# A mixture-of-experts stage on one core: pairs of token and expert sorted without padding, steps of 96 sorted rows, results scattered inside the loop

## The chip, the cores and the metric

One core of one Trainium2 chip runs the whole program. The metric is the device time of one execution in microseconds (us), the median of several runs. The engines are called PE (TensorE matmul, PEld its weight loads), DVE (VectorE), ACT (ScalarE), POOL (GpSimd) and SP (SyncE, which here only issues DMAs); PEq is the sequencer that feeds TensorE.

## What is computed

The input is 2 x 512 tokens of 256 numbers, all in float32. A transformer layer follows: attention with a gated linear unit and a layer norm (unchanged by this edit), and then a mixture of 32 experts, of which each token takes 4, beside one shared expert:

```
x = _layernorm(x + attention(x))                  # 1024 tokens x 256
scores = sqrt(softplus(flat @ router_w.T))        # 1024 x 32
_, idx = top_k(scores + expert_bias, 4)
topv = topv / (topv.sum(-1) + 1e-20)
def _clamped_swiglu(x, wg, wu, wd):               # wg, wu: 128 x 256; wd: 256 x 128
    g = clip(x @ wg.T, -7, 7); u = clip(x @ wu.T, -7, 7)
    return silu(g) * u @ wd.T
out = sum over the 4 chosen experts of topv * _clamped_swiglu(flat, expert)
out = out + _clamped_swiglu(flat, shared expert)
x = _layernorm(x + flat + out)
```

(The last line is short for x plus the layer's output, normed.) There are 1024 x 4 = 4096 pairs of a token and an expert.

## The kernel before

Precision comes from splitting. Each float32 operand of an expert matmul is kept as two float16 parts, high and low, and a product takes three float16 matmuls: high x high, high x low, low x high. The helper `three` (line 383) issues them. The weights of 32 experts and of the shared one, 768 columns each, stay in SBUF as `w_hi` and `w_lo`; they are loaded through a ring of three (SP), scaled and split by ACT (line 1046) and DVE (line 643) during attention.

After attention and the router (to about 107 us) the program counts, with one-hot matmuls on TensorE, how many pairs each expert has (`rank_mm`), and lays the pairs out in **slots**: 64 tiles of 128 rows, each tile belonging to one expert, the last tile of an expert padded. DVE works out each expert's count of tiles, the expert of each tile (`te_row`) and each pair's position (`count_tiles`, `tile_experts`, `find_slots`, `list_operands`, lines 834 to 872). A product of one-hots (`token_list_mm`, line 557) turns positions into `token`, the list of row numbers.

Then the **slot loop** runs 64 times, in Fori loops unrolled by 8 on TensorE and by 4 on DVE and ACT. For slot m:

- POOL gathers 128 token rows from DRAM by an indirect DMA (line 349), up to 8 ahead.
- TensorE turns them (two float32 transposes, line 497), ACT and DVE write the high and low parts (lines 1188 and 884).
- TensorE multiplies: rows stationary, weights moving, 256 columns each, 6 matmuls for gate and up. The weights' place depends on the slot's expert, so it is an address held in a register of TensorE's sequencer: `w[:, bass.ds(e + c * 2 * I, D)]`, where `e` comes from `te_row` by `weights_of` (line 580, one load of 12 values every 8 slots).
- DVE clips (line 890), ACT applies silu (line 1192), DVE multiplies (line 900), TensorE turns the product (line 507), ACT and DVE split it (lines 1196 and 895), and TensorE multiplies by the down weights: 3 matmuls of 256 columns.
- ACT copies the result out (line 1203), SP stores it (line 325) to the slot's rows in DRAM.

The stages of several slots are interleaved in program order (turn two slots ahead, down four behind), and every engine works through its list in order. Afterwards 8 tiles of the shared expert run through the same steps with static addresses. When all slots are stored, POOL gathers, for each of 8 token tiles and 4 choices, 128 result rows (line 360, 32 indirect DMAs). DVE adds them up with their shares (line 991), takes the norm's statistics (lines 1018, 1019, 1000 to 1006), ACT writes the normed tile (line 1235) and SP stores it.

Of the kernel before, what the change touches and what calls it, by code (L numbers as in the profile page):

```python
# [2 lines left out]

# [3 lines left out]
F32 = mybir.dt.float32  # L7
F16 = mybir.dt.float16
I32 = mybir.dt.int32
# [14 lines left out]
SLOTS = 64  # L24
# [4 lines left out]
AHEAD = 8  # L29
# [26 lines left out]
def attn_moe_program(nc, x, consts, small, rbias, expand, project, router, experts, out):  # L56
    x1_dram = nc.dram_tensor("x1_rows", [B * S, D], F32)
    y_dram = nc.dram_tensor("slot_rows", [SLOTS * P, D], F32)

    with ExitStack() as ctx:  # L60
# [11 lines left out]
        w_in = sb("w_in", [P, RING, WE])  # L72
# [3 lines left out]
        ex_w = sb("ex_w", [P, DC, NEXP])  # L76
        pj_w = sb("pj_w", [P, 2 * DC, D])
        rt_w = sb("rt_w", [P, DC, E])
        x_sb = sb("x_sb", [P, T, D])
        z_sb = sb("z_sb", [P, T, D])  # L80
        x1 = z_sb
        hT = sb("hT", [P, DC, B * S])
        x1T = hT
        qT = sb("qT", [QK, B * S])
        kT = sb("kT", [QK, B * S])
        locT = sb("locT", [P, DC, B * S])
        val = sb("val", [P, T, D])
        gl = sb("gl", [P, 2, S])
        gv = sb("gv", [P, 2, D])
        bmat = sb("bmat", [P, S])  # L90
        s_sb = gl
        p_sb = sb("p_sb", [P, 2, S])
        pT = sb("pT", [P, S])
        aT = sb("aT", [P, 2, D])
# [9 lines left out]
        lg = sb("lg", [P, T, E])  # L104
        ra = sb("ra", [P, T, E])
        re_ = sb("re_", [P, T, E])
        rb = sb("rb", [P, T, E])
        rc = sb("rc", [P, T, E])
        score = sb("score", [P, T, E])
        sel = sb("sel", [P, T, E])  # L110
# [10 lines left out]
        ntd = sb("ntd", [E, E])  # L121
        ntcol = sb("ntcol", [E, 1])
        base = sb("base", [P, E])
        ends = sb("ends", [P, E])
        posb = sb("posb", [P, T, E])
# [5 lines left out]
        te_row = sb("te_row", [1, SLOTS], I32)  # L131
        token = sb("token", [P, SLOTS], I32)
        beyond = sb("beyond", [P, SLOTS])

        ohr = ex_w[:, :, :].rearrange("p c n -> p (c n)")[:, 0:T * K * P // 2].bitcast(F16).rearrange("p (r n) -> p r n", n=T * K)
        idt = gl[:, :, :].rearrange("p a n -> p (a n)").bitcast(F16).rearrange("p (s n) -> p s n", n=T * K)


        xg = val
        y_sb = hT[:, 0, :].rearrange("p (a n) -> p a n", a=4)  # L140
        xT = hT[:, 1, :].bitcast(F16).rearrange("p (a n) -> p a n", a=4)
        work = x_sb[:, :, :].rearrange("p t d -> p (t d)")

        def ring(at, count, width):
            return work[:, at:at + count * width].rearrange("p (a n) -> p a n", a=count)

        gu, sg, hh = ring(0, 2, 2 * I), ring(4 * I, 2, I), ring(6 * I, 2, I)
        hTs = work[:, 8 * I:8 * I + 4 * P].bitcast(F16).rearrange("p (a n) -> p a n", a=4)
        shared = locT[:, :, :].rearrange("p c (t d) -> p (c t) d", d=D)

# [68 lines left out]
        tile1h_ready = sem("tile1h_ready")  # L219
        idt_ready = sem("idt_ready")  # L220
# [12 lines left out]
        ht_done = sem("ht_done")  # L233
# [3 lines left out]
        y_ready = sem("y_ready")  # L237
        y_stored = [sem(f"y_stored{n}") for n in range(4)]
        yg_in = [sem(f"yg_in{t}") for t in range(T - 1)]
        yg_last = [sem(f"yg_last{k}") for k in range(K)]  # L240
# [29 lines left out]
        x1_rows = x1_dram.ap().rearrange("(t p) d -> t p d", p=P)  # L270
        y_rows = y_dram.ap()


        SLOT_RUN, SHARED_RUN = range(SLOTS), range(SLOTS, SLOTS + T)

        def among(tile, run):

            return not isinstance(tile, int) or tile in run

# [17 lines left out]
        def _(sp):  # L297
# [9 lines left out]
            sp.dma_start(rt_w[:, :, :], router).then_inc(ld_pj, 16)  # L307
            for e in range(RING):
                sp.dma_start(w_in[:, e, :], experts[:, e, :]).then_inc(ld_w[e], 16)
# [11 lines left out]
            with sp.Fori(0, SLOTS // 4) as n:  # L321
                for j in range(4):

                    sp.wait_ge(y_ready, 4 * n + (j + 1))
                    sp.dma_start(y_rows[bass.ds(n * (4 * P) + j * P, P), :], y_sb[:, j, :]).then_inc(y_stored[j], 16)
# [6 lines left out]
        @block.gpsimd  # L332
        def _(pool):

            pool.wait_ge(consts_ready, 1)
            pool.wait_ge(ex_done, 2 * JOBS)
            pool.tensor_copy(ohr[:, :, :], iota16.unsqueeze(2).to_broadcast([P, P, T * K])).then_inc(counted, 1)  # L337
            pool.wait_ge(exp_ready, T)
            pool.tensor_copy(idt[:, :, :], iota16[:, 0:SLOTS].unsqueeze(2).to_broadcast([P, SLOTS, T * K])).then_inc(counted, 1)

            pool.wait_ge(x1_stored, 16 * T)
            pool.wait_ge(token_ready, 1)


            for m in range(SLOTS):
                if m >= AHEAD:

                    pool.wait_ge(xt_done, m - AHEAD + 1)
                pool.indirect_dma_start(  # L349
                    xg[:, m % AHEAD, :], None, x1_dram.ap(),  # L350
                    bass.IndirectOffsetOnAxis(ap=token[:, m:m + 1], axis=0),
                    bounds_check=B * S - 1, oob_is_err=False).then_inc(gath[m % AHEAD], 16)

            pool.wait_ge(slots_ready, 1)
            for j in range(4):
                pool.wait_ge(y_stored[j], 16 * SLOTS // 4)
            for t in range(T):
                for k in range(K):
                    n = t * K + k
                    pool.indirect_dma_start(  # L360
                        yg[:, n, :], None, y_rows,
                        bass.IndirectOffsetOnAxis(ap=slot_i[:, n:n + 1], axis=0)).then_inc(yg_in[t] if t < T - 1 else yg_last[k], 16)

        @block.tensor
        def _(pe):
# [121 lines left out]
            XT, GU, HT, DN = (2, 7), (3, 4), (5, 6), (0, 1)  # L487

            def turn_rows(m, j, arrived):
                if isinstance(m, int) and m >= SLOTS:  # L490

                    rows = x1[:, m - SLOTS, :]
                else:
                    pe.wait_ge(gath[j % AHEAD], arrived)
                    rows = xg[:, j % AHEAD, :]
                for c in range(DC):
                    mm = pe.transpose(bank[XT[j % 2]][:, c * P:(c + 1) * P], rows[:, c * P:(c + 1) * P], ident)  # L497
                mm.then_inc(xt_done, 1)
# [10 lines left out]
            def down_mm(m, j, w):  # L509

                if isinstance(m, int) and m in SLOT_RUN[-2:]:
                    pe.wait_ge(y_ready, m - 1)
                if isinstance(m, int) and m in SHARED_RUN[-2:]:
                    pe.wait_ge(shared_ready, m - 1 - SLOTS)
                pe.wait_ge(ht_ready, m + 1)
                three(bank[DN[j % 2]][:, 0:D], [[hTs[:, j % 4, part * P:(part + 1) * P] for part in range(2)]],
                      w[DC:DC + 1]).then_inc(dn_done, 1)
# [20 lines left out]
            def starts_mm():  # L538
                pe.wait_ge(ntcol_ready, 1)

                pe.wait_ge(smax_ready, T)
                pe.matmul(bank[1][:, 0:2 * E], ntcol[:, :].to_broadcast([E, P]), cst[0:E, C_TRI:C_TRI + 2 * E],
                          start=True, stop=True).then_inc(start_done, 1)

            def tile_experts_mm():
                pe.wait_ge(te_ready, 1)
                pe.matmul(bank[1][0:1, 0:P], te_col[:, :], ident, start=True, stop=True).then_inc(ter_done, 1)

            def token_list_mm():
# [3 lines left out]

                for n in range(T * K):
                    if n % K == 0:
                        pe.wait_ge(idt_ready, n // K + 1)
                    mm = pe.matmul(bank[0][:, 0:SLOTS], ohr[:, :, n], idt[:, :, n],  # L557
                                   start=(n == 0), stop=(n == T * K - 1))
# [5 lines left out]
            tile_experts_mm()  # L564
            token_list_mm()
            pe.wait_ge(te_loaded, 1)

            pe.wait_ge(wlo_ready, EW)
            pe.wait_ge(at_ready, T)
            pe.wait_ge(r_dve, 6)  # L570
            pe.wait_ge(token_ready, 1)

            def parts_at(e):


                return [[w[:, bass.ds(e + c * 2 * I, D)] for w in (w_hi, w_lo)] for c in range(DC + 1)]

            def weights_of(first, m, back, count):

                _, es = nc.values_load_multi_w_load_instructions(  # L580
                    te_row[0:1, bass.ds(m - back, back + count)], engines=[mybir.EngineType.PE],
# [724 lines left out]
```

## Time and profile before

| | |
|---|---|
| median of 3 runs | 279.0 us (278.65 to 279.74) |
| the profiled execution's own time | 277.9 us |
| its span, first to last instruction | 276.0 us |
| mean granted TensorE clock | 0.843 of full speed |
| busy: PE, DVE, ACT, POOL | 67%, 75%, 56%, 37% |
| chain that ended last: PE, DVE, POOL, DMA, issue | 45%, 17%, 11%, 10%, 8% |

The shares are means over stages with different limits, so the stages have to be read apart: attention with the weights' splitting (0 to 107 us), making the token list (107 to 128), the slot loop (128 to 222), the shared tiles (222 to 238, with POOL's gathers of results beginning at 227), and the tail (to 276). "Issue" in the chain is time in which an engine waited for nothing that the profile shows. The two levels of TensorE's clock are 1.0 (2.4 GHz) and 0.5 (1.2 GHz).

### The profile page before, as it was taken

How to read it: one execution, taken by the hardware profiler on the slowest of the kernel's cores; microseconds unless marked ns; L12 is line 12 of the kernel's file. 1: busy time of each engine (PE TensorE's matmuls, PEld its weight loads, DVE VectorE, ACT ScalarE, POOL GpSimd, SP SyncE). 2: the span in 40 equal slices, each digit the busy share in tenths (PEclk: the TensorE clock that was granted, in tenths of full speed). 3: DMA queues.
4: the chain of work that ended last, by engine and by line, in shares of the span. 5: the costliest groups of instructions: out<-in, count | busy, mean ns of one | idle time of the engine just before them, and what ended most of it. 6: DMA issues, size and time to landing. Idle time of an engine off the chain costs nothing.

```text
span 276.0 us, 5346 instructions
## 1 busy us (share of the span) xinstructions
PE 185.5 (67%) x1316; PEld 143.5 (52%) x1317; DVE 206.3 (75%) x626; ACT 154.6 (56%) x449; POOL 101.3 (37%) x102
## 2 busy tenths in 40 slices
PE   0599972999978363066899889898899979300000
PEld 0344430678967242053788879797798857100000
DVE  2896678488898888932789788787888859875662
ACT  2697667357666420312778768787777765321222
POOL 0000031000020000017777777776762017777760
PEclk9999995599997757555999999999999999955555
DMA  6846664634655600003255564452322233344441
GB/s 199 336 167 214 184 215 119 171 113 125 174 160 146 219 19 0 1 0 97 62 147 158 172 178 131 148 155 91 105 85 95 97 116 96 100 123 138 119 123 63
DMA packets 23359, 35.62 MB, mean 129 GB/s; under 512 B 4901, under 2 KB 16302, under 8 KB 23344
## 3 DMA queue, kind: packets, MB, share of 16 engines
q1 hardware_dynamic: 18736, 27.03, 30.4%
q0 software_dynamic: 4608, 8.41, 11.4%
q8 instruction: 7, 0.11, 0.2%
q14 instruction: 8, 0.07, 0.1%
HBM read 29.12 MB, written 10.49 MB: 143 GB/s over the span
## 4 chain that ended last, share of the span: by engine, by line
PE 45%; DVE 17%; POOL 11%; DMA 10%; issue 8%; ACT 6%; POOLq 1%; SPq 0%; ACTq 0%; DVEq 0%
PE bank L383 22%; POOL w_hi L360 11%; DMA w_in<-in_experts 6%; PE bank L497 5%; PE bank L453 5%; DVE w_lo L643 4%; PE bank L439 3%; PE bank L507 3%; PE bank L418 2%; PE bank L557 2%; ACT w_hi L1046 1%; DMA x_sb<-in_x 1%; DMA w_hi<-slot_rows,slot_i 1%; ACT hT L1058 1%; DMA val<-x_rows,token 1%
## 5 line engine op out<-in xcount | busy, mean ns | idle before, releaser
L349 POOL DMA_INDIRECT val<-x_rows,token x64 | 64.0, 1001 | 64.1 <-DVE token L879 42.2
L383 PE MATMUL bank<-w_hi,hT 128*128 (+1 forms) x288 | 60.4, 277 | 1.1 <-DVE hT L884 0.8
L1188 ACT ACTIVATE hT<-bank 128x256 f16<-128x256 f32 x72 | 27.5, 384 | 29.8 <-PE bank L497 28.2
L360 POOL DMA_INDIRECT w_hi<-slot_rows,slot_i x32 | 31.5, 985 | 27.5 <-DMA slot_rows<-hT 18.0
L383 PE MATMUL bank<-w_lo,hT 128*128 (+1 forms) x144 | 39.8, 276 | 0.0
L643 DVE SCALAR_TENSOR_TENSOR w_lo<-w_in,w_hi 128x768 f16<-128x768 f32 x33 | 33.3, 1022 | 7.5 <-ACT w_hi L1046 7.4
L884 DVE TENSOR_TENSOR hT<-bank,hT 128x256 f16<-128x256 f32 x72 | 30.3, 421 | 7.8 <-ACT hT L1188 7.8
L383 PE MATMUL bank<-w_hi,x_sb 128*128 (+1 forms) x144 | 35.1, 273 | 0.6 <-DVE locT L940 0.3
L1046 ACT ACTIVATE w_hi<-w_in 128x768 f16<-128x768 f32 x33 | 27.5, 836 | 9.2 <-DMA w_in<-in_experts 8.9
L890 DVE TENSOR_SCALAR x_sb<-bank 128x256 f32<-128x256 f32 x72 | 30.0, 416 | 2.3 <-PE bank L383 1.5
L383 PEld LDWEIGHTS bank<-w_hi,hT 128*128 128x128 f16 x288 | 28.6, 99 | 5.1 <-DVE hT L884 1.1
L497 PE MATMUL bank<-cst,val 128*128 128x128 f32 x128 | 25.3, 280 | 5.1 <-DMA val<-x_rows,token 5.1
L900 DVE TENSOR_TENSOR x_sb<-x_sb 128x128 f32<-128x128 f32 x72 | 21.0, 292 | 9.9 <-ACT x_sb L1192 6.8
L507 PE MATMUL bank<-cst,x_sb 128*128 128x128 f32 x72 | 20.6, 286 | 8.0 <-issue 5.3
L1203 ACT ACTIVATE hT<-bank 128x256 f32<-128x256 f32 x64 | 24.5, 384 | 1.8 <-PE bank L383 1.2
L1192 ACT ACTIVATE x_sb<-x_sb 128x128 f32<-128x128 f32 x72 | 21.8, 303 | 3.0 <-DVE x_sb L890 2.9
L895 DVE TENSOR_TENSOR x_sb<-bank,x_sb 128x128 f16<-128x128 f32 x72 | 20.5, 285 | 3.6 <-ACT x_sb L1196 3.5
L1196 ACT ACTIVATE x_sb<-bank 128x128 f16<-128x128 f32 x72 | 19.4, 269 | 3.9 <-PE bank L507 3.7
L497 PEld LDWEIGHTS bank<-cst,val 128*128 128x128 f32 x128 | 16.4, 145 | 6.6 <-issue 4.8
L383 PE MATMUL bank<-w_lo,x_sb 128*128 (+1 forms) x72 | 19.6, 273 | 0.0
L1235 ACT ACTIVATE p_sb<-gl,nt,rs 128x256 f32<-128x256 f32 x8 | 4.8, 599 | 23.6 <-DVE nt L1006 23.6
L337 POOL COPY ex_w<-sc 128x4096 f16<-128x4096 f16 x1 | 3.6, 3593 | 38.6 <-PE bank L383 38.6
(146 smaller groups left out, 375.6 us busy)
## 6 DMA issues: line engine op xcount, KB each, us to landing
w_in<-in_experts SPq DMA_DIRECT2D x33, 384.0 KB, 3.5
slot_rows<-hT SPq DMA_DIRECT2D x64, 128.0 KB
x_sb<-in_x SPq DMA_DIRECT2D x2, 512.0 KB, 4.7
x_rows<-z_sb SPq DMA_DIRECT2D x8, 128.0 KB, 3.2
val<-x_rows,token POOLq DMA_INDIRECT x64, 2.8
out<-p_sb SPq DMA_DIRECT2D x8, 128.0 KB, 2.6
cst<-in_consts SPq DMA_DIRECT2D x1, 740.5 KB, 7.6
ex_w<-in_expand SPq DMA_DIRECT2D x1, 576.0 KB, 4.9
```

Source lines behind the costliest of these rows:

```text
L349: pool.indirect_dma_start(xg[:, m % AHEAD, :], None, x1_dram.ap(), bass.IndirectOffsetOnAxis(ap=token[:, m:m + 1], axis=0), bounds_check=B ...
L360: pool.indirect_dma_start(yg[:, n, :], None, y_rows, bass.IndirectOffsetOnAxis(ap=slot_i[:, n:n + 1], axis=0)).then_inc(yg_in[t] if t < T ...
L383: mm = pe.matmul(dst, lefts[c][a_], rights[c][b_], start=(c == 0 and a_ + b_ == 0), stop=(c == n - 1 and a_ == 1))
L497: mm = pe.transpose(bank[XT[j % 2]][:, c * P:(c + 1) * P], rows[:, c * P:(c + 1) * P], ident)
L507: pe.transpose(bank[HT[j % 2]][:, 0:P], hh[:, j % 2, :], ident).then_inc(ht_done, 1)
L643: dve.scalar_tensor_tensor(out=w_lo[:, cols], in0=w_in[:, e % RING, :], scalar=UP, in1=w_hi[:, cols], op0=ALU.mult, op1=ALU.subtract).then ...
L884: dve.tensor_tensor(xT[:, j % 4, D:2 * D], bank[(2, 7)[j % 2]][:, 0:D], xT[:, j % 4, 0:D], ALU.subtract).then_inc(xt_ready, 1)
L890: dve.tensor_scalar(gu[:, j % 2, :], bank[(3, 4)[j % 2]][:, 0:2 * I], ALPHA * UP, -ALPHA * UP, ALU.min, ALU.max).then_inc(clipped, 1)
L1046: act.activation(w_hi[:, e * WE:(e + 1) * WE], w_in[:, e % RING, :], ACT.Copy, scale=UP).then_inc(whi_ready, 1)
L1188: act.activation(xT[:, j % 4, 0:D], bank[(2, 7)[j % 2]][:, 0:D], ACT.Copy).then_inc(xth_ready, 1)
L1192: act.activation(sg[:, j % 2, :], gu[:, j % 2, 0:I], ACT.Silu, scale=1.0 / UP).then_inc(silu_ready, 1)
L1203: act.activation(y_sb[:, j % 4, :], bank[j % 2][:, 0:D], ACT.Copy, scale=1.0 / (UP * UP)).then_inc(y_ready, 1)
```

## The change

- **No padding.** The 4096 pairs are sorted by expert into 4096 rows, in 32 tiles of 128. POOL gathers 32 tiles instead of 64 (6 ahead). TensorE turns them two tiles at a time, and ACT and DVE keep their high and low parts, turned, in SBUF as `xd` (features on partitions, sorted rows along the free axis).
- **Steps.** A step is up to 96 sorted rows of one expert, at any first row. There are always 74 steps, worked in 37 pairs. The weights are now stationary and the rows moving: per step 12 matmuls for gate and up and 6 for down, each of 96 columns. Both operands have addresses from registers: `w_row` (where the expert's weights are) and `r_row` (the first row). The gated product comes out turned already, so line 507's transposes and their evictions go. A step past its expert's end computes rows that a later step overwrites.
- **Results turned back.** ACT puts each step's result into `yd` (turned, at the step's first row). Once rows can't change any more, TensorE turns them back two tiles at a time, DVE and ACT copy them out in turn, and POOL scatters each tile by an indirect DMA to the row of its token and choice: 32 scatters inside the loop, after its 32 gathers in POOL's order. Behind the loop SP loads each token tile's 4 x 128 result rows with one plain DMA of 512 KB, 8 in all, in place of POOL's 32 gathers.
- **Shared expert first**, as 4 units of 256 tokens, right behind the token list. Everything is unrolled; the loops are gone.
- Small: `tile_experts` is split into `step_experts` and `step_rows`; `homes` works out where each result goes; SP stores one constant row to DRAM ahead of the first expert weights; buffers share regions of SBUF.

The core of the diff (the work of TensorE, then DVE, ACT, POOL and SP; the loops of DVE and ACT are shortened to the order of their calls):

```diff
+W = 96
+STEPS = (ROWS + E * (W - 1)) // W
+PAIRS = STEPS // 2
+SHARED = T // 2
+UNITS = SHARED + PAIRS
-AHEAD = 8
+AHEAD = 6
...
+        def twos_needed(pair):
+            return min(TWOS, ceil((pair + 1) * 2 * W / (2 * P))) if pair >= 0 else 0
+        def twos_final(pair):
+            return max(0, (ROWS - W * (STEPS - 2 * (pair + 1))) // (2 * P)) if pair >= 0 else 0
...
-            def gate_up_mm(m, j, w):
-                pe.wait_ge(xt_ready, m + 1)
-                xs = [[xT[:, j % 4, (part * DC + c) * P:(part * DC + c + 1) * P] for part in range(2)] for c in range(DC)]
-                three(bank[GU[j % 2]][:, 0:2 * I], xs, w[0:DC]).then_inc(gu_done, 1)
-            def turn_h(m, j):
-                pe.wait_ge(hh_ready, m + 1)
-                pe.transpose(bank[HT[j % 2]][:, 0:P], hh[:, j % 2, :], ident).then_inc(ht_done, 1)
+            def weights_of(expert, j):
+                if isinstance(expert, int):
+                    return [w[:, expert * WE + j * P:expert * WE + (j + 1) * P] for w in (w_hi, w_lo)]
+                return [w[:, bass.ds(expert + j * P, P)] for w in (w_hi, w_lo)]
+            def gate_up_mm(u, experts, rows):
+                if u >= 2:
+                    pe.wait_ge(clipped, u - 1)
+                n = 2 * cols_of(u) // len(experts)
+                for half in range(2):
+                    for i, expert in enumerate(experts):
+                        dst = bank[GU[u % 2]][:, (half * len(experts) + i) * n:(half * len(experts) + i + 1) * n]
+                        mm = three(dst, [weights_of(expert, 2 * c + half) for c in range(DC)], rows[i])
+                mm.then_inc(gu_done, 1)
+            def down_mm(u, experts):
...
+                    for i, expert in enumerate(experts):
+                        for c in range(DC):
+                            at = (i * DC + c) * W
+                            mm = three(bank[DN[u % 2]][:, at:at + W], [weights_of(expert, 4 + c)],
+                                       [[hTs[:, u % 3, part, i * W:(i + 1) * W] for part in range(2)]])
...
+            for s in range(LAST_SLOT):
+                pair = s - SHARED
+                if s == 2:
+                    step_rows_mm()
+                    pe.wait_ge(te_loaded, 2)
+                if 0 <= pair < PAIRS and pair % BLOCK == 0:
+                    step_values(pair)
...
+                elif s < UNITS:
+                    gate_up_mm(s, rows_of[pair][0],
+                               [[[xd[:, part * DC + c, bass.ds(r, W)] for part in range(2)] for c in range(DC)]
+                                for r in rows_of[pair][1]])
+                for b in turned_back_in(s):
+                    turn_back(b, s)
+                for b in turned_in(s):
+                    turn_rows(b)
+                if 0 <= s - 2 < UNITS:
+                    down_mm(s - 2, rows_of[s - 2 - SHARED][0] if s - 2 >= SHARED else None)
...
+            for s in range(LAST_SLOT):                      # DVE
+                if s == 1:
+                    homes()
+                    chosen_scores(0)
+                if s == 2:
+                    step_rows()
+                    shares()
+                clip(s)
+                for b in turned_in(s - 1): low_rows(b)
+                low_h_of(s - 1)
+                gate_times_up(s)
+                shared_rows(s - 3)                          # of the shared units
+                take_back(b)                                # even blocks
...
+            for s in range(LAST_SLOT):                      # ACT
+                for b in turned_in(s - 1): high_rows(b)
+                silu(s)
+                put(s - 3, 0, rows_of[done][0])
+                take_back(b)                                # odd blocks
+                put(s - 3, 1, rows_of[done][1])
+                high_h_of(s)
...
+            for j in range(TILES):                          # POOL
+                pool.wait_ge(y_odd if j // 2 % 2 else y_even, j // 4 + 1)
+                pool.indirect_dma_start(
+                    y_dram.ap(), bass.IndirectOffsetOnAxis(ap=home[:, j:j + 1], axis=0),
+                    y_sb[:, j % 4, :], None).then_inc(homed[j % 4], 16)
...
+            for j in range(4):                              # SP
+                sp.wait_ge(homed[j], 16 * TILES // 4)
+            for t in range(T):
+                sp.dma_start(yg[:, t * K:(t + 1) * K, :], y_rows[t]).then_inc(yg_in[t], 16)
```

## Rows read from the trace of the kernel before

**Rows 1.** Busy time of each engine by stretch; then PEclk, DMA share, GB/s

```profile
core 0: us, PE busy (x) PEld busy (x) DVE busy (x) ACT busy (x) POOL busy (x), PEclk, DMA share, GB/s
107.00:120.00 13.00, 4.42 (x44) 3.63 (x42) 9.09 (x21) 3.29 (x8) 0.00 (x0) 0.51 0.00 1
128.00:222.00 94.00, 86.87 (x755) 75.94 (x756) 77.32 (x254) 71.43 (x252) 59.91 (x61) 0.98 0.40 124
222.00:238.00 16.00, 13.33 (x106) 9.96 (x106) 12.24 (x42) 9.21 (x29) 8.66 (x9) 1.00 0.34 107
238.00:276.00 38.00, 0.00 (x0) 0.00 (x0) 22.39 (x81) 8.04 (x24) 22.87 (x24) 0.53 0.39 111
```

**Rows 2.** The chain that ended last, slot loop: start us, us, what

```profile
152.51 0.33 PE bank L507
152.83 0.72 PE bank L383 x6
...
162.09 0.66 PE bank L383 x6
...
163.29 0.95 issue
164.24 0.32 PE bank L507
```

**Rows 3.** One line's instructions, L383, whole span; PEldq is the sequencer

```profile
L383 PEldq FUSED_REGOPS  x192: 42/46/51, 128.1 to 223.1; - x192
L383 PEldq ALU_OP  x192: 32/32/42, 128.4 to 223.2; - x192
```

**Rows 4.** The same view, 152.4 to 154.3, lines L383, L501, L515, L494

```profile
L383 PEldq FUSED_REGOPS  x6: 42/46/46, 152.6 to 154.2; - x6
...
L383 PEldq ALU_OP  x5: 32/32/32, 152.7 to 154.0; - x5
...
L501 PEldq ALU_OP  x2: 32/32/32, 152.5 to 153.6; - x2
...
L515 PEldq ALU_OP  x2: 32/32/32, 153.2 to 154.1; - x2
...
L494 PEldq FUSED_REGOPS  x1: 42/42/42, 153.1 to 153.1; - x1
```

**Rows 5.** The same view, L580: the loads of register values

```profile
L580 PEldq TENSOR_LOAD <-te_row x8: 786/1024/1080, 127.2 to 209.5; - x8
```

**Rows 6.** Groups of instructions by shape: xcount | busy us, mean ns | idle before

```profile
L349 POOL DMA_INDIRECT val<-x_rows,token x64 | 64.0, 1001 | 64.1 <-DVE token L879 42.2 <-issue 17.1 <-PE bank L497 4.8
...
L890 DVE TENSOR_SCALAR x_sb<-bank 128x256 f32<-128x256 f32 x72 | 30.0, 416 | 2.3 <-PE bank L383 1.5
...
L900 DVE TENSOR_TENSOR x_sb<-x_sb 128x128 f32<-128x128 f32 x72 | 21.0, 292 | 9.9 <-ACT x_sb L1192 6.8
...
L658 DVE TENSOR_TENSOR w_lo<-hT,w_hi 128x512 f16<-128x512 f32 x4 | 2.8, 693 | 1.1 <-ACT w_hi L1060 1.0
```

**Rows 7.** Timeline of DVE and PE while the token list is made: start us, us

```profile
107.72 0.19 DVE L834 TENSOR_SCALAR ntile_i<-bank 128x32 int32<-128x32 f32 x1
...
115.00 2.27 DVE L872 TENSOR_TENSOR ex_w<-ex_w,slot_r 128x4096 f16<-128x4096 f16 x1
...
117.33 4.14 PE L557 MATMUL bank<-gl,ex_w 128*128 128x64 f16 x32 [6.59 <-DVE ex_w L872]
```

**Rows 8.** Timeline of the tail's last two token tiles: start us, us

```profile
264.80 0.49 DVE L991 SCALAR_TENSOR_TENSOR gl<-w_hi,pk,locT 128x256 f32<-128x256 f32 x1 [2.44 <-DMA w_hi<-slot_rows,slot_i]
...
267.35 0.18 DVE L1019 BATCH_NORM_AGGREGATE mv<-bst 128x2 f32<-128x6 f32 x1
...
270.96 0.18 DVE L1019 BATCH_NORM_AGGREGATE mv<-bst 128x2 f32<-128x6 f32 x1
```

**Rows 9.** DMA issues of the page: xcount, KB each, us to landing

```profile
x_sb<-in_x SPq DMA_DIRECT2D x2, 512.0 KB, 4.7
...
val<-x_rows,token POOLq DMA_INDIRECT x64, 2.8
```

More of the change, by code:

```diff
@@ L2 @@
 from itertools import islice
+from math import ceil
 import concourse.bass as bass
@@ new lines, in turn_back @@
+            def turn_back(b, slot):
+                pe.wait_ge(y_put, 2 * (slot - 3 - SHARED))
+                if b >= 2:
+                    pe.wait_ge(y_odd if b % 2 else y_even, b // 2)
+                for i in range(2):
+                    for c in range(DC):
+                        mm = pe.transpose(bank[YT[b % 2]][:, (i * DC + c) * P:(i * DC + c + 1) * P],
+                                          yd[:, c, (2 * b + i) * P:(2 * b + i + 1) * P], ident)
+                mm.then_inc(yt_done, 1)
@@ L563, in _ @@
             starts_mm()
-            tile_experts_mm()
             token_list_mm()
-            pe.wait_ge(te_loaded, 1)
             pe.wait_ge(wlo_ready, EW)
-            pe.wait_ge(at_ready, T)
+            pe.wait_ge(y1_ready, T)
+            pe.wait_ge(x1t_ready, T)
             pe.wait_ge(r_dve, 6)
[L571 to L581, printed above, removed]
-                    min_val=0, max_val=(E - 1) * WE,
-                    skip_runtime_bounds_check_because="the experts' numbers were bounded where they were counted")
-                return {first - back + i: parts_at(e) for i, e in enumerate(es)}
@@ L612, in _, with step_values @@
-            turn_rows(SLOTS, SLOTS, None)
-            turn_rows(SLOTS + 1, SLOTS + 1, None)
-            ws = {m: parts_at(E * WE) for m in SHARED_RUN}
-            for m in range(SLOTS, SLOTS + T + 4):
-                step(m, m, SHARED_RUN, ws, {(m + 2) // AHEAD: None})
+            rows_of = {}
+            BLOCK = 4
+            def step_values(pair):
+                n = min(2 * BLOCK, STEPS - 2 * pair)
+                steps = slice(2 * pair, 2 * pair + n)
+                _, ws = nc.values_load_multi_w_load_instructions(
+                    w_row[0:1, steps], engines=[mybir.EngineType.PE], min_val=0, max_val=(E - 1) * WE,
+                    skip_runtime_bounds_check_because="the experts' numbers were bounded where they were counted")
+                _, rs_ = nc.values_load_multi_w_load_instructions(
+                    r_row[0:1, steps], engines=[mybir.EngineType.PE], min_val=0, max_val=ROWS,
+                    skip_runtime_bounds_check_because="the rows were bounded where they were counted")
+                for i in range(n // 2):
+                    rows_of[pair + i] = (ws[2 * i:2 * i + 2], rs_[2 * i:2 * i + 2])
@@ L898, in gate_times_up @@
-            def gate_times_up(m, j):
-                dve.wait_ge(silu_ready, m + 1)
-                dve.tensor_tensor(hh[:, j % 2, :], sg[:, j % 2, :], gu[:, j % 2, I:2 * I], ALU.mult).then_inc(hh_ready, 1)
+                lists = bank[0][:, 0:K * TILES]
+                with nc.allow_low_precision(reason="one of the four is a whole number up to B * S, the others are 0"):
+                    dve.tensor_reduce(token[:, :], lists.rearrange("p (k j) -> p j k", k=K), AX, ALU.add).then_inc(token_ready, 1)
@@ new lines, in put, with take_back @@
+            def put(u, i, row):
+                act.wait_ge(dn_done, u + 1)
+                act.wait_ge(y_put, 2 * (u - SHARED) + i)
+                act.activation(yd[:, :, bass.ds(row, W)],
+                               bank[DN[u % 2]][:, i * DC * W:(i + 1) * DC * W].rearrange("p (c n) -> p c n", c=DC),
+                               ACT.Copy, scale=1.0 / (UP * UP)).then_inc(y_put, 1)
+            def take_back(b):
+                act.wait_ge(yt_done, b + 1)
+                if b >= 2:
+                    for i in range(2):
+                        act.wait_ge(homed[2 + i], 16 * (b // 2))
+                act.activation(y_sb[:, 2:4, :], bank[YT[1]][:, :].rearrange("p (i d) -> p i d", d=D), ACT.Copy).then_inc(y_odd, 1)
@@ new lines, in _, with step_values @@
+            rows_of = {}
+            BLOCK = 4
+            def step_values(pair):
+                n = min(2 * BLOCK, STEPS - 2 * pair)
+                _, rows = nc.values_load_multi_w_load_instructions(
+                    r_row[0:1, 2 * pair:2 * pair + n], engines=[mybir.EngineType.Activation], min_val=0, max_val=ROWS,
+                    skip_runtime_bounds_check_because="the rows were bounded where they were counted")
+                for i in range(n // 2):
+                    rows_of[pair + i] = rows[2 * i:2 * i + 2]
```

484 lines of the change are left out of this document (263 added, 221 removed).

## The prediction

> **What bounds the kernel now.** I read the page first, for the shares, then the busy times by stretch [rows 1]. From 128 to 222 us PE is busy 86.9 of 94.0 us at clock 0.98, DVE 77.3 and ACT 71.4: the slot loop is TensorE's. Then the chain inside that loop [rows 2]: it is PE, with one break of 0.95 us per 8 slots; from the turn at 152.51 to the one at 164.24 eight slots take 11.73 us, 1.47 us each, and 64 slots take the 94 us. Six matmuls of 256 columns take 0.66 us, 0.11 us each. Behind it, from 238 us, PE does nothing and POOL is busy 22.9 of 38 us with DVE at 22.4: POOL's gathers of results set that pace. The list of tokens comes before the loop: its last big DVE step ends at 117.27 and the list's matmuls at 121.5 [rows 7].
>
> The view that decides this case is one that the busy shares leave out: TensorE's **sequencer**. Its register operations stand under line 383 as PEldq [rows 3]: 192 + 192 = 384, which is 6 for each of the 64 slots. A slot's nine matmuls with an address from a register use six different ones (high and low part of three weight blocks). So an address is computed once, with one operation, and used again for free. The operations last only 32 to 46 ns, but they don't follow each other that closely. Right behind a break, when the sequencer had to refill an empty engine, 6 + 5 + 2 + 2 + 1 = 16 of them start between 152.5 and 154.2 us [rows 4]: 15 intervals in 1.7 us, **0.113 us each**, the matmuls and weight loads between them included. Nine such operations in a slot make 1.02 us, against 12 matmuls x 0.11 = 1.31 us of the array. The sequencer is hidden now, at 78% of the array's time.
>
> **The change, part by part.**
>
> *TensorE's array.* A pair of steps is 36 matmuls of 96 columns, 96/256 x 0.11 = 0.041 us each, 1.49 us. Turning in and back is 16 + 16 blocks of 4 transposes, 128 x 0.11 / 37 = 0.38 us per pair. Sum 1.87 us, 69 us for 37 pairs, where 64 slots take 94. This is the gain that the change offers.
>
> *TensorE's sequencer.* Different register addresses in a pair: weights, 2 experts x 6 blocks x 2 parts = 24; rows, 2 experts x 2 chunks x 2 parts = 8, if the second half (up) finds those of the first again, as the slot's repeated addresses do [rows 3]. That is 32. The 72 weight loads and matmuls are 2.25 per operation, much like the 24 per 9 of a slot, so the measured cadence fits: 32 x 0.113 = 3.62 us. The loads of values are two of 8 each per 4 pairs; the shortest of now, that of 8 values, takes 0.786 us [rows 5]: 2 x 0.786 / 4 = 0.39 us. For some 5 waits and the static transposes I add 0.14, an estimate. Sum **4.15 us per pair**, over twice the array's 1.87. A smaller matmul doesn't hide its own addressing any more: 0.041 us of array work each, about 0.11 us of sequencer for little more than one of them. 37 x 4.15 = 154 us.
>
> Bounds: below, a register operation costs only its own duration, 39 ns on average [rows 3], 32 x 0.039 = 1.25 us, and the sequencer is hidden again; above, the rows' addresses are computed again for the second half, 40 operations, 4.52 + 0.53 = 5.05 us. I take the cadence, since it is measured where nothing else held the sequencer up.
>
> The Trainium skill's page "Runtime: NRT & Kernel Launch", section "Instruction fetch mechanics", gives an issue floor of about 20 cycles per instruction for the sequencer, any instruction. By that, 32 + 72 and a dozen others at 17 ns (1.2 GHz) would be 2.0 us per pair, and the other engines would set the loop; the trace shows 0.113 us from one register operation to the next with under three other instructions between [rows 4], so it doesn't agree, and I follow the trace.
>
> *DVE per pair.* Clip 384 columns: between 416 ns for 256 and 693 for 512 [rows 6], 0.55; two operations on 192 columns, between 292 ns for 128 and 416 for 256, 0.35 each; low rows 0.69 x 16/37 = 0.30; copies out 0.68 x 8/37 = 0.15. Sum 1.70 us. ACT does the same count of passes on the same sizes (silu, high part, two puts of 192, high rows, copies out): about 1.8 us. Both lie under 4.15.
>
> *POOL.* A gather takes 1.00 us and 0.30 to the next, 1.30: eight slots of 1.47 us each leave it room [rows 2, 6]. 32 gathers are 42 us, over before the 22nd pair needs the last. Scatters aren't in the trace; from the gathers, 1.30 each, twice that as the upper bound. They come one block of two per 1.33 pairs from pair 16 on, 5.5 us apart at my pace: 2.6 us of work, hidden, and still hidden at 5.2. If the loop were fast (2.1 us a pair), 2.8 us apart, they would be just hidden. Taking 32 gathers of results off the tail is the change's second gain.
>
> *Until the first pair.* The list is over half the tiles and the expert work moved behind it: its matmuls end at about 120 instead of 121.5 [rows 7]. Then TensorE runs two shared units' gate and up (24 matmuls at clock 0.5, 0.22 each, 5.3 us) and waits for the steps' values, which DVE writes only after clip, silu and product of unit 1, with `homes` (about 1.3) and `chosen_scores` (1.4) in between: about 130.5. Units 2 and 3, eight transposes and two downs are 44 matmuls at 0.11 to 0.22, 4.8 to 9.7; I take 7.5. First pair at **138** (134 to 142). The stored constant row adds an SP issue of some 0.4 us ahead of the weights, inside this bound.
>
> *Behind the last pair.* Clip, silu, product, two parts, down, put, turn back and copy out: about 5 us after TensorE's last pair; two scatters 2.6; landing 2.8 as a gather's [rows 9]: 10 us. Then SP's first plain load of 512 KB, 4.7 us at most by the same size at the start [rows 9]; I take 4.4. The other seven follow it closer than DVE needs them. DVE then adds tile after tile. From row 264.80 to the end of the next statistics at 267.53 it needs 2.73 us where all its data is there [rows 8], so 8 x 2.73 = 21.8, where POOL's four gathers gave it a tile per 5.2 us. The last tile's norm and store: from 271.14 to the end at 276.0, 4.9 [rows 8]. Together 41 us, against 54 us from the loop's end at 222 to 276 now; the shared tiles' 16 us moved ahead [rows 1].
>
> *Sum.* 138 + 153.6 + 41.1 = 332.7 us of span; the execution's own time lies 277.9 - 276.0 = 1.9 above its span, and the median 1.1 above that execution: 335.7, **336 us**. The loop costs 60 more than the 94 us now, moving the shared expert and waiting for the values gives back little, and the tail returns some 13.
>
> **Rivals.**
>
> (a) *The sequencer isn't the limit; the loop goes with POOL and DVE.* Register operations would have to overlap with matmul issue, so that only their 39 ns count. For it: those durations [rows 3], and that the sequencer never shows as a bound in the loop now. Against: their cadence [rows 4]. The pair would be 2.1 us (DVE 1.70 with hand-overs, PE 1.87, POOL's 2.6 per 1.33 pairs), so 138 + 78 + 41 + 3 = **260 us**, faster. It decides at 2.6 us per pair, where the sum is 279: an operation would have to cost under 0.065 us. The skill's 20-cycle floor, named above, is this case too.
>
> (b) *40 operations or more per pair,* the rows' addresses computed twice: 5.05 us, 138 + 187 + 41 + 3 = **369 us**. For it: eight more addresses are kept over a half, more than any slot keeps now. Against: an expression used again wasn't computed again [rows 3].
>
> (c) *Partly cheaper:* 20 operations' worth, because addresses of one expert are derived together. About 2.8 us, **286 us**. Against: high and low part, a constant apart, take an operation each now.
>
> (d) *The clock.* With the array at 1.87 of 4.15 us TensorE is 45% busy; at 34% it had 0.51, at 92% 0.98 [rows 1]. At 0.5 the array needs 3.7 us, still under 4.15, but bursts behind waits would show: some 0.3 more per pair, **347 us**.
>
> **How the numbers follow.** My forecast, with (d) as its upper part, has 0.66: 320 to 352. (b) has 0.14, (a) 0.12, (c) 0.08. The predicted time is 336. The range leaves out (a) and (c), 0.20 together, and takes in (b) and a register cadence or start somewhat better: 300 to 372. A change within 0.5%, 1.4 us, is about what this measurement can't tell from none. Slower holds the forecast, (b) and most of (c): 0.87; faster is (a) and a little: 0.12; same 0.01.
>
> **What would show each step.** Register operations of the pair loop: 32 per pair (1184 in all), 0.11 us apart; PE's idle time ended by issue, not by DVE or DMA; a pair every 4.15 us; PE busy far under 90% and its clock perhaps at 0.5; first pair near 138; POOL's scatters about 1.3 us each with gaps; the tail 41 us, DVE at 2.7 us per tile. I'm wrong if pairs come at 2 to 2.6 us, with DVE or POOL ending the waits. A pair of 5 us with 40 operations speaks for (b).

## The result and the profile after

The changed kernel takes **338.9 us** (median of 4 runs, 336.7 to 339.6) where the kernel before takes 278.8 on the same chip (4 runs, 277.2 to 279.7): 1.215 times as long, 95% interval 1.207 to 1.223. Forecast were 336 and a range of 300 to 372. The profiled execution took 339.1 us, with a span of 337.3.

First the page of the changed kernel: busy times, the granted clock in 40 slices, the chain's shares by engine, then two groups (busy, mean ns | idle before and its releaser).

```profile
PE 242.2 (72%) x1988; PEld 181.5 (54%) x1988; DVE 183.2 (54%) x499; ACT 137.7 (41%) x353; POOL 67.4 (20%) x71
...
PEclk9999956999955576977796969759959797895555
...
PE 53%; DVE 21%; DMA 11%; issue 7%; ACT 5%; POOL 1%; SPq 1%; POOLq 0%; DVEq 0%; ACTq 0%
...
L447 PE MATMUL bank<-front,w_hi 128*128 x592 | 86.8, 231 | 15.6 <-issue 12.7
L1016 DVE TENSOR_SCALAR rings<-bank 128x384 f32<-128x384 f32 (+1 forms) x41 | 23.4, 571 | 101.9 <-PE bank L447 101.9
```

Read alone, this page points to TensorE's array as the bound: PE has over half of the chain, DVE waits 101.9 us for it, issue has 7%. The stretches (the columns of [rows 1]) say the same at first sight. The last row is an excerpt of the loop, for comparison with other kernels below.

```profile
134.70:292.00 157.30, 141.71 (x1412) 112.34 (x1412) 56.72 (x135) 52.53 (x160) 45.44 (x48) 0.85 0.13 42
...
309.00:337.30 28.30, 0.00 (x0) 0.00 (x0) 21.92 (x80) 7.93 (x24) 0.00 (x0) 0.50 0.51 167
140.00:210.00 70.00, 62.60 (x624) 49.89 (x623) 26.18 (x62) 25.32 (x73) 19.50 (x21) 0.83 0.15 42
```

The pair loop runs from 134.7 us, where the first matmul of a routed pair starts, to 292.0: 157.3 us, where the slot loop took 94 [rows 1]. PE is "busy" for 141.7 us of it, 90%. From 309 us on DVE alone sets the pace, busy 21.9 of 28.3 us, where POOL's gathers took 22.9 of 38 [rows 1]. What is wrong with the 90% shows in the chain, the view of [rows 2]:

```profile
168.03 1.37 issue
169.39 2.09 PE bank L447 x18
...
171.56 0.55 PE bank L447 x6
172.11 0.55 PE bank L558 x4
172.67 0.68 PE bank L447 x12
```

18 matmuls take 2.09 us, 0.116 each. In the slot loop six took 0.66 us, 0.11 each [rows 2], but those had 256 columns and these have 96. The array has less than half the work per matmul, and the matmuls don't follow each other faster. Each record's duration, about 0.2 us, overlaps with the next ones, so the busy time hides that the array's own work (0.041 us a matmul, scaled from the 0.11) is less than half of the distance. The rows of TensorE's sequencer show what stands between them. Its register operations over the whole span, as in [rows 3], and its two loads of values, as in [rows 5]:

```profile
L447 PEldq FUSED_REGOPS  x592: 46/46/83, 134.6 to 296.0; - x198
...
L447 PEldq ALU_OP  x444: 32/32/42, 134.9 to 296.2; - x148
```
```profile
L674 PEldq TENSOR_LOAD <-w_row x10: 589/600/802, 132.2 to 287.9; - x10
```
```profile
L677 PEldq TENSOR_LOAD <-r_row x10: 543/590/602, 133.0 to 288.8; - x10
```

That is 1036 operations, 28 per pair. The two loads once in four pairs are the break of 1.37 us in the chain. And within a pair, from 169.2 to 173.3 us, as [rows 4]:

```profile
L447 PEldq FUSED_REGOPS  x16: 46/46/79, 169.3 to 172.9; - x16
...
L447 PEldq ALU_OP  x12: 32/32/32, 169.5 to 173.1; - x12
```

The time went like this: start to first pair +6.7 us (128 to 134.7), the loop +63.3 (94 to 157.3), the tail -8.7 (54.0 to 45.3). Together +61.3, which is the difference of the spans, 337.3 - 276.0.

### The profile page after: what moved, and what is told of

It is laid out like the page before. It is cut to its first block, busy times and chain, and to the rows that moved or that the text cites. A ratio compares the mean times of both kernels' runs of the same rounds, so it can differ in the third digit from the quotient of the medians.

```text
span 337.3 us, 6611 instructions
## 1 busy us (share of the span) xinstructions
PE 242.2 (72%) x1988; PEld 181.5 (54%) x1988; DVE 183.2 (54%) x499; ACT 137.7 (41%) x353; POOL 67.4 (20%) x71
## 4 chain that ended last, share of the span: by engine, by line
PE 53%; DVE 21%; DMA 11%; issue 7%; ACT 5%; POOL 1%; SPq 1%; POOLq 0%; DVEq 0%; ACTq 0%
PE bank L447 38%; DMA front<-in_experts 6%; DVE w_lo L733 3%; PE bank L517 3%; DVE middle L1118 3%; PE bank L558 3%; PE bank L503 3%; PE bank L568 3%; DVE rings L1016 2%; PE bank L482 2%; DMA out<-rings 2%; DMA middle<-in_expand 2%; DVE front L1009 1%; ACT rings L1391 1%; ACT w_hi L1173 1%
## 5 line engine op out<-in xcount | busy, mean ns | idle before, releaser
L447 PE MATMUL bank<-front,w_hi 128*128 x592 | 86.8, 231 | 15.6 <-issue 12.7
L1016 DVE TENSOR_SCALAR rings<-bank 128x384 f32<-128x384 f32 (+1 forms) x41 | 23.4, 571 | 101.9 <-PE bank L447 101.9
L447 PEld LDWEIGHTS bank<-front,w_hi 128*128 x592 | 47.3, 104 | 38.8 <-issue 20.3
L447 PE MATMUL bank<-front,w_lo 128*128 x296 | 64.2, 222 | 0.1
L417 POOL DMA_INDIRECT logit_work<-x_rows,token x32 | 31.0, 970 | 72.4 <-PE bank L558 46.1
L424 POOL DMA_INDIRECT choice_rows<-cst,home x32 | 31.1, 971 | 72.2 <-DVE cst L1044 48.5
L733 DVE SCALAR_TENSOR_TENSOR w_lo<-front,w_hi 128x768 f16<-128x768 f32 x33 | 32.6, 998 | 8.3 <-ACT w_hi L1173 8.2
L447 PE MATMUL bank<-rings,w_hi 128*128 128x96 f16 x296 | 34.2, 236 | 0.7 <-ACT middle L1343 0.4
L1173 ACT ACTIVATE w_hi<-front 128x768 f16<-128x768 f32 x33 | 27.7, 838 | 11.5 <-DMA front<-in_experts 11.4
L447 PEld LDWEIGHTS bank<-front,w_lo 128*128 x296 | 30.7, 104 | 1.0
L447 PE MATMUL bank<-rings,w_lo 128*128 128x96 f16 x148 | 30.8, 234 | 0.0
```

The source lines that it names most:

```text
L417: pool.indirect_dma_start(xg[:, j % AHEAD, :], None, x1_dram.ap(), bass.IndirectOffsetOnAxis(ap=token[:, j:j + 1], axis=0)).then_inc(gath[ ...
L424: pool.indirect_dma_start(y_dram.ap(), bass.IndirectOffsetOnAxis(ap=home[:, j:j + 1], axis=0), y_sb[:, j % 4, :], None).then_inc(homed[j % ...
L447: mm = pe.matmul(dst, lefts[c][a_], rights[c][b_], start=(c == 0 and a_ + b_ == 0), stop=(c == n - 1 and a_ == 1))
L733: dve.scalar_tensor_tensor(out=w_lo[:, cols], in0=w_in[:, e % RING, :], scalar=UP, in1=w_hi[:, cols], op0=ALU.mult, op1=ALU.subtract).then ...
L1016: dve.tensor_scalar(gu[:, u % 2, 0:n], bank[GU[u % 2]][:, 0:n], ALPHA * UP, -ALPHA * UP, ALU.min, ALU.max).then_inc(clipped, 1)
L1173: act.activation(w_hi[:, e * WE:(e + 1) * WE], w_in[:, e % RING, :], ACT.Copy, scale=UP).then_inc(whi_ready, 1)
```

## The experiments

Theory T: TensorE's sequencer, computing an address for each new weight block and row, sets the pair's time. Rivals: the array with its small matmuls (R1), its clock, and the handing over between engines and gathers. "Pair" below is the distance of one pair's first gate matmul to the next one's, averaged over the loop (4.30 us in the changed kernel). e1, e2, e3, e5 and b2 were run once each and e4 and e6 twice, so only differences of several us are read from them. Expectations often speak of the span, which is some 2 us shorter than the time.

**e1_static: both values are constants.** The order and number of matmuls stay; the values that depend on the router are left out, so the steps work on fixed experts and rows.

```diff
-                _, ws = nc.values_load_multi_w_load_instructions(w_row[0:1, steps], ...)
+                ws = [(2 * pair + i) % E for i in range(n)]
-                _, rs_ = nc.values_load_multi_w_load_instructions(r_row[0:1, steps], ...)
+                rs_ = [55 * (2 * pair + i) for i in range(n)]
```

> The changed kernel with constants in place of both register values on TensorE: experts 0 to 31 in turn, first rows 55 apart (so the steps work on the wrong rows and experts; sizes, counts and order of all instructions stay, and the loads of values go). If the sequencer's register operations set the pair: no such operation is left, a pair falls from 4.25 to about 2.1 us (array 1.9, DVE 1.7 and hand-overs), the span from 337 to about 258. If 96-column matmuls with 72 weight loads per pair are slow in themselves (weight loads not hidden, the clock), the pair stays near 4.2 and the span near 335.

Measured: 265.5 us, pair 2.29 us, no register operation left. The loop falls from 157 to 85 us when the sequencer's operations and loads go, and the kernel is faster than the one before (277.8 beside it). The same 70 us as in the last row above, and its chain:

```profile
140.00:210.00 70.00, 60.28 (x1183) 57.42 (x1181) 46.93 (x112) 44.08 (x135) 34.68 (x37) 1.00 0.22 68
```
```profile
163.05 1.22 PE bank L447 x24
...
164.29 0.56 DVE rings L1012
164.85 0.61 DVE front L1005
...
165.51 1.22 PE bank L447 x24
```

1183 matmuls in the time of 624, and PE is *less* busy, 60.3 us against 62.6. Busy time therefore doesn't measure what the array does here. The granted clock is 1.00 instead of 0.83, but that can't be the cause: the array's 1.87 us per pair would be some 2.25 at 0.83 (an estimate), far under 4.30. 24 matmuls take 1.22 us, 0.051 each. The pair still isn't the array's 1.87 us: the next pair's rows wait for DVE, which clips (0.56) before it writes the low part of turned rows (0.61). In the loop TensorE sits idle for 7.9 us until that low part is written, and for another 3.1 us until ACT has copied into `yd`. So a different limit, a round trip between TensorE and the engines behind it, comes next. The pair is 0.2 us longer than the 2.1 of rival (a) and of the expectation, 7 us over the loop.

**e2_rows_static and e3_weights_static: one of the two edits each.** The first replaces only `rs_`, the second only `ws`.

> Only the first rows are constants on TensorE (55 apart; wrong rows are worked on), the weights' addresses stay in registers. The page of the changed kernel has 28 register operations per pair where 24 + 8 addresses were counted. If the cost goes by operations, 24 stay, each 0.118 us with its matmuls, plus one load of 8 values per 4 pairs: 24 x 0.118 + 0.16 + 0.5 = 3.5 us per pair, span about 309. If only the weights' 24 counted and the rows' addresses were free, nothing changes but the load: 4.1 us, 331.

> Only the experts are constants on TensorE (0 to 31 in turn; wrong experts), the rows' addresses stay in registers. By the sequencer theory up to 8 operations are left in a pair, 0.95 us, and all 72 matmuls and loads fit beside them: the pair is no longer the sequencer's, 2.1 to 2.4 us, span 260 to 270. By the array theory no change.

Measured: 308.5 us with a pair of 3.51 us where the rows are constant, 275.3 us with 2.52 us where the weights are. Their operations (24 and 8 per pair):

```profile
L447 PEldq FUSED_REGOPS  x444: 42/46/51, 133.8 to 266.1; - x148
...
L447 PEldq ALU_OP  x444: 32/32/42, 133.9 to 266.3; - x148
```
```profile
L447 PEldq FUSED_REGOPS  x296: 42/46/51, 134.7 to 226.1; - x148
```

The timeline gives the price of an operation directly. TensorE's matmuls come in groups of three (two with `w_hi`, one with `w_lo`), and the distance of the groups' starts can be read. The first fence is the changed kernel, where the first half of a pair (gate) needs new rows and new weights, the second (up) new weights only; then e3, at the same two places; then e2.

```profile
169.39 0.34 PE L447 MATMUL bank<-front,w_hi 128*128 x2 [1.37 <-issue]
...
169.79 0.34 PE L447 MATMUL bank<-front,w_hi 128*128 x2
...
170.93 0.26 PE L447 MATMUL bank<-front,w_hi 128*128 x2
...
171.17 0.26 PE L447 MATMUL bank<-front,w_hi 128*128 x2
```
```profile
175.08 0.34 PE L447 MATMUL bank<-front,w_hi 128*128 x2
...
175.33 0.34 PE L447 MATMUL bank<-front,w_hi 128*128 x2
...
175.79 0.25 PE L447 MATMUL bank<-front,w_hi 128*128 x2
...
175.92 0.25 PE L447 MATMUL bank<-front,w_hi 128*128 x2
```
```profile
172.24 0.26 PE L447 MATMUL bank<-front,w_hi 128*128 128x96 f16 x2
...
172.48 0.26 PE L447 MATMUL bank<-front,w_hi 128*128 128x96 f16 x2
```

| group of three | operations | us | per operation |
|---|---|---|---|
| e3, up (rows used again) | 0 | 0.13 (three matmuls of the array: 0.12) | - |
| e2; changed kernel, up | 2 | 0.24 | 0.12 |
| e3, gate (new rows) | 2 | 0.25 | 0.125 |
| changed kernel, gate (both new) | 3 | 0.39 | 0.13 |

The operations per group follow from the counts: 28 per pair is 2 in each of twelve groups and one more in four, and the trace has them in those places. A group with operations takes 0.12 to 0.13 us for each, whatever the address is for, and nothing is paid for one used again. By these prices the pair is 4 x 0.39 + 8 x 0.24 = 3.48 us for the groups and 0.34 for the loads of values (1.37 / 4). The rest of 4.30, 0.48, is what is left over: turning rows, small waits and the low clock (below). T holds.

e2 came out as expected. e3's span, 273.5 us, was 3.5 us above its range: its pairs wait for DVE as e1's do, with 8 operations on top.

**e4_w128 and e5_w64: the width of a step.** If the array's time counts, wider steps cost more per pair and narrower ones less. If addresses count, a pair costs the same and only the number of pairs matters.

```diff
-W = 96
-STEPS = (ROWS + E * (W - 1)) // W
+W = 128            # e5: 64
+STEPS = 64         # e5: 96
-DIV_UP, DIV_SHIFT = 683, 16
+DIV_UP, DIV_SHIFT = 512, 16    # e5: 1024, 16
```

> Steps of up to 128 rows in place of 96: 64 steps in 32 pairs, all else as in the changed kernel and the output right. By the sequencer theory a pair costs what it did (28 operations), 4.25 us: 32 x 4.25 = 136, 21 us less, span 316. If columns set the pair, it takes 4/3 as long, 5.7 us, 181 us, span 361.

> Steps of up to 64 rows: 96 steps in 48 pairs, all else as in the changed kernel, output right. The four runs before gave 4.29 us per pair at 96 rows and 4.34 at 128. If a pair is priced by its 28 register operations whatever its width: 48 x 4.3 = 206, 49 us more than 157, span about 386. If columns had a share in it, a pair of 64 columns would be nearer 2.9 us: 139, span 319.

Measured: 321.1 us with 32 pairs at 4.35, and 379.4 us with 48 pairs at 4.20. With 64, 96 and 128 columns per matmul the pair is 4.20, 4.30 and 4.35 us. This comparison is weaker than it looks, since the granted clock fell with the columns, so that the array's time changed less than they did. e5's loop:

```profile
140.00:210.00 70.00, 63.24 (x622) 50.35 (x622) 21.33 (x62) 20.71 (x72) 15.21 (x17) 0.51 0.12 34
```

The granted clock is 0.51, the lower of the two levels, where the changed kernel has 0.83 and e4 0.93, and as many matmuls start (622 against 624). The distance of single groups of three with two operations (up) is the cleaner test. The first fence is e4 with the clock at 1.00, the second e5 with the clock at 0.50:

```profile
170.65 0.28 PE L447 MATMUL bank<-front,w_hi 128*128 x2
...
170.89 0.28 PE L447 MATMUL bank<-front,w_hi 128*128 x2
```
```profile
173.49 0.29 PE L447 MATMUL bank<-front,w_hi 128*128 x2
...
173.72 0.28 PE L447 MATMUL bank<-front,w_hi 128*128 x2
```

It is 0.24 us with 128 columns, 0.24 with 96 and 0.23 with 64, the last at half the clock. The columns don't set it, and neither does the clock: R1 falls, by this and by e1.

The clock does cost something where the changed kernel's 96 columns and its float32 transposes meet the lower level. Two of its pairs, each from its first gate matmul to the next pair's, with four transposes and no load of values in either:

```profile
204.16:208.20 4.04, 3.88 (x40) 2.98 (x41) 1.31 (x3) 0.58 (x2) 0.00 (x0) 1.00 0.00 0
```
```profile
194.90:199.38 4.48, 4.48 (x40) 3.90 (x41) 1.55 (x5) 1.60 (x6) 0.49 (x1) 0.50 0.01 2
```

The four pairs that run wholly at the lower level take 4.37 to 4.48 us, about 0.4 more. With a mean clock of 0.85 some 30% of the loop is at that level, so the clock costs about 0.1 us per pair, 4 us in all (an estimate).

**e6_wide208: one step of up to 208 rows in place of a pair.** A unit then has one expert and about half the addresses (14, from `x408` + `x306` operations in 51 units).

```diff
-W = 96
+W = 208
+PER = 1
-PAIRS = STEPS // 2
+PAIRS = STEPS // PER
```

The puts, waits and loads of values follow `PER`, values are loaded for 8 units at once, and four buffers share space.

> The changed kernel with one step of up to 208 rows per unit in place of two of 96: 51 units, 14 register operations each. By the sequencer theory a unit is 2.15 us of sequencer against 18 x 0.089 + 0.36 = 2.0 us of the array, both near one another: 51 x 2.2 = 112 us where 37 pairs take 157, span about 292. If it were not the sequencer, more padding columns (10608 in place of 7104 a matmul) would make it slower: 220 us and more, span 400. Either way it stays above the kernel before.

Measured: 310.0 us, ratio to before 1.113 (1.107 to 1.119). That is 29 us better than the changed kernel, so fewer addresses help, but it misses the expected 2.2 us per unit by 0.28. The chain names the place:

```profile
181.72 0.59 DVE rings L1018
182.32 0.61 DVE front L1011
182.92 0.15 issue
183.07 1.48 PE bank L449 x12
```

It is e1's round trip. Rows are turned two units ahead, and a unit is now half as long. In 16 units TensorE waits for DVE's low part, 9.1 us together, of the 14 that are missing (51 x 0.28). From the last unit's start to the end it is 50.2 us, where the changed kernel has 47.7. The 12 matmuls in 1.48 us are 0.123 each.

**b1_unrolled: the kernel before, its sequencer relieved.** [rows 2] show a break of 0.95 us per 8 slots, for a load of values [rows 5]. Here TensorE's loop is written out and values are loaded for two slots at a time.

```diff
-            with pe.Fori(1, SLOTS // AHEAD - 1) as n:
-                ws = weights_of(0, AHEAD * n, 4, AHEAD)
...
+            ws = {}
+            for m in range(SLOTS + 4):
+                if m < SLOTS and m % 2 == 0:
+                    ws.update(weights_of(m, m, 0, 2))
+                if m - 2 in SLOT_RUN:
+                    turn_h(m - 2, m + 2)
+                if m in SLOT_RUN:
+                    gate_up_mm(m, m, ws[m])
```

Then `turn_rows(m + 2, ...)` and `down_mm(m - 4, ...)`, as before.

> The kernel before, with TensorE's slot loop written out and each slot's register value loaded two slots at a time in place of 12 values and a branch per 8 slots; everything else untouched. The sequencer then has 6 operations and half a small load per slot, under the array's 1.31 us, and the breaks of 0.95 us per 8 slots go: 8 x 0.95 = 7.6 us less, 270 us. If a load of two values stops TensorE as long as one of 12 does (1.0 us), the loop grows by 32 x 0.9 - 7.6, 21 us: 299. This would be a version faster than both.

Measured: **271.9 us** (6 runs), ratio to before 0.976 (0.973 to 0.979). It is faster than both kernels. Its chain has no break; a slot is 1.31 us, 12 matmuls x 0.11:

```profile
151.67 0.66 PE bank L383 x6
152.32 0.22 PE bank L497 x2
152.54 0.33 PE bank L383 x3
152.87 0.11 PE bank L507
152.98 0.66 PE bank L383 x6
```

The two kernels' loads, before at the break of [rows 2] and in b1, show why. Before, the load starts at 163.01 us, when the last matmul issued ahead of it starts too (163.02), so nothing covers it. In b1 five more matmuls start behind the load's start, the last 0.52 us after it. b1 takes away the loop's branches as well as the large loads, and no run separates the two.

```profile
L580 PEldq TENSOR_LOAD <-te_row x1: 1074/1074/1074, 163.0 to 163.0; - x1
```
```profile
L580 PEldq TENSOR_LOAD <-te_row x1: 537/537/537, 152.1 to 152.1; - x1
```

**b2_static: b1 with constants for the experts,** as e1 does it for the changed kernel.

> As the one before, with constants in place of the register values (experts 0 to 31 in turn, wrong ones): the sequencer of the kernel before has no register operation in its slot loop any more. If it was hidden behind the array there (1.02 against 1.31 us), this gives no more than the breaks: 64 x 1.31 = 84, span 266 to 268. If register operations held up that kernel too, the slot falls under 1.31 us.

Measured: 272.9 us, a slot again 1.31 us, no faster than b1. In the slot loop the same six operations per slot were hidden behind 256 columns, as the prediction said. The expected span of 266 to 268 was too low (271.0): it took the loop as 64 x 1.31 = 84 us, and the loop runs from 127.2 to 216.1, 89 us. Its first slots wait for the first gathers, and six matmuls of 256 columns take 1.28 us there, not 0.66: the clock is at its lower level.

b2 and e1 are the two designs without their address work: 272.9 and 265.5 us. The slot loop is then 89 us and the pair loop 85 (37 x 2.29). The pair loop starts 7 us later (134.1), and what follows it is 10 us shorter (45 against 55, with the shared tiles moved ahead of the loop). So without address work the sorted pairs would shorten the loop by only some 4 us.

## Why the prediction was right

The direction, the mechanism and nearly the size (336 against 338.9) came from one step: the sequencer's cadence behind a break [rows 4], applied to the addresses in a pair. e1, e2 and e3 show it by taking the operations away. Term by term:

- **The pair, 4.15; measured 4.30.** Two errors in its main term offset each other. 32 operations were counted and there are 28: eight row addresses beside the weights' cost four more, not eight (alone, in e3, they are eight). In exchange one takes 0.12 to 0.13 us, not 0.113: 28 of them 3.48 us, against 3.62. The loads of values cost 0.34 against 0.39. What was too small is the rest, 0.14 for waits and static transposes against 0.48: the four transposes of a block alone take 0.55 us in the chain where they come (`PE bank L558 x4`), and 0.9 to 1.0 at the lower clock.
- **First pair, 138; measured 134.7.** The list's matmuls ended at 117.9 instead of 120, and TensorE's wait for the steps' values was shorter than worked out: it resumed at 126.7, not 130.5, as this row shows.

```profile
126.72 0.61 PE L447 MATMUL bank<-middle,w_hi 128*128 128x256 f16 x2 [3.68 <-DVE r_row L986]
```

- **Behind the last pair, 41.1; measured 45.3.** Most of the miss is the scatters: 13.9 us from the loop's end to the last one landed, not 10. Results come two tiles at a time, and behind the loop's end eight scatters are issued, from 294.46 to 304.4 us, the last six with nothing but POOL's own 1.27 us between their starts. The prediction counted the last two alone:

```profile
294.46 0.97 POOL L424 DMA_INDIRECT choice_rows<-cst,home  x1 [3.39 <-DVE cst L1044]
...
303.43 0.97 POOL L424 DMA_INDIRECT choice_rows<-cst,home  x1 [0.30 <-issue]
```

  Two copies out of PSUM also waited 2.9 and 3.7 us for an earlier scatter from the same buffer to land. The first plain load took 4.0 us (4.4 predicted). DVE took 2.86 us per tile instead of 2.73, 23.3 us for all; the last tile's norm and store 4.1 (4.9). This is its first step, behind the first load:

```profile
309.94 0.49 DVE L1118 SCALAR_TENSOR_TENSOR middle<-w_hi,pk,z_sb 128x256 f32<-128x256 f32 x1 [10.99 <-DMA w_hi<-choice_rows]
```

- **POOL.** A scatter was priced as a gather, 1.30 us from one to the next. It is 0.97 + 0.30, and the scatters inside the loop are hidden. The price was right.
- **Sum.** +3.7 in the loop, -3.3 before it, +4.2 behind it: the nearness of 336 to 338.9 is partly luck.

Of the signs to look for, three didn't show. The register operations were 28 per pair, not 32. PE was 90% busy, not "far under 90%". And the idle time put down to issue is only 12.7 us of the loop, in nine pieces of 1.4 us, all of them behind loads of values; behind DVE it is 1.7 us. A sequencer that spaces matmuls 0.12 us apart leaves no idle time in records of 0.2 us. The figure to ask for was matmuls per us, not the busy share.

The rivals: (a), a sequencer that doesn't count, would have been 260 us; the register operations' own 32 to 46 ns don't tell their price. The Trainium skill's page "Runtime: NRT & Kernel Launch", section "Instruction fetch mechanics", has an issue floor of about 20 cycles per instruction, from which the prediction's estimate was 2.0 us for a pair; the pair took 4.30 and e2 and e3 show 0.12 us per register operation, so the runs don't agree with it as a price for these. (b), 40 operations, fell by the count: no address was computed again in the second half. (c) was right in kind, since some rows' addresses are got together with others, but it saves 4 operations of 32, not 12. (d) was right in kind: pairs at the lower level took 0.4 us more, but few did, some 0.1 us per pair over the loop instead of 0.3. Of the array's "gain that the change offers", 25 us, little was there to be had: with constants the pair is 2.29 us, not 1.87, since DVE's round trip ends later, and the loop 85 us, where b1 gets the slot loop of the kernel before to 1.31 us a slot without sorting anything.

Left open: why a register operation with its own 32 to 46 ns takes 0.12 us of the sequencer. The records behind 169.39 us narrow it down: an operation starts at 169.417, the weight load that needs it at 169.512, that load's matmul at 169.519, and the next operation only at 169.541. Operation, load and matmul go one after the other, and the largest part, 0.05 us (0.03 behind an ALU_OP), lies between the operation's end and the load's start. No run shows what happens in it.

## What to carry to other kernels

Count the different register addresses per unit of work on each engine, multiply by the cadence that the trace shows where the sequencer is catching up, and set it beside the array's time. Halving a matmul doesn't halve its address. When a matmul engine looks 90% busy, divide the matmuls by the time and compare with the same shape elsewhere; and where an address must come from a register, spend it on as many columns as possible and use it again before the next. In a loop that already hides its addresses, look at the loads of values and the branches: here, taken together, they gave 2.4%.

## What the runs showed that was not expected

- Two operands from registers in one matmul cost three operations per group of three matmuls, 0.39 us, not the four (about 0.48) that the separate counts would give; in the groups from 169.27 us on, the first matmul, which needs a new weight block and a new row, has a single FUSED_REGOPS of 65 to 79 ns ahead of it, where others take 46.
- Loading values for two slots at a time costs nothing visible: the load of 0.54 us is covered by matmuls issued ahead of it. The load for eight slots, 1.07 us at the loop's head, has no matmul left to cover it and costs 0.95 us (b1 against before).
- With half of the matmuls, PE's busy time was higher (62.6 us of 70 against 60.3).
